# Graph attention layer: all slabs from the third row group on turned by DMA, loads in 4 KB pieces, four compare buffers

## The diff under test

From slab 32 on, every slab is turned by a DMA transpose instead of every second one. A load was half a slab per DMA, in pieces of 512 columns of one row (2 KB); two of them filled a buffer. Now one DMA of 1 MB fills a buffer with half the rows of two neighbouring slabs, in pieces of 1024 columns (4 KB), so packing a slab takes the masks of two loads. Normalizing starts one load further ahead. There are four compare buffers instead of two, and six of the packed buffers, used from slab 20 on, lie elsewhere than before.

```diff
@@ -32,17 +32,19 @@
     SLABS = NC // SC
     RING = 4
     MB = 4
-    KB = 6
+    KB = 2
+    KL = 6
     TB = 4
     DB = 4
     SIDE_BITS = (0x01010101, 0x02020202)
     STEEP = 1e30
-    IB = 2
+    IB = 4
     PB = 4
     AHEAD = 2
     PACK_LEAD = 4
     NORM_LEAD = 6
     FIRST_DMA = 32
+    FIRST_LONG = 20
     PACK_RAMP, NORM_RAMP = SLABS + 4, SLABS + 5
     C1 = D + 1
     CW = D + 2
@@ -62,17 +64,12 @@
 
 
         slabs = sb("slabs", [P, RING * SLAB], I32)
-        slab = [slabs[:, k * SLAB:(k + 1) * SLAB].rearrange("p (q h m) -> p q h m", q=2, h=2) for k in range(RING)]
+        slab = [slabs[:, k * SLAB:(k + 1) * SLAB].rearrange("p (h m) -> p h m", h=2) for k in range(RING)]
         mask_bytes = [sb(f"mask{k}", [P, SLAB], U8) for k in range(MB)]
-        mask = [m[:, :].rearrange("p (q m h) -> p q h m", q=2, h=2) for m in mask_bytes]
-        mask_ints = [m[:, :].bitcast(I32).rearrange("p (q w) -> p q w", q=2) for m in mask_bytes]
-        x_sign = sb("x_sign", [P, XR * GROUP], F32)
-        x_ints = x_sign[:, :].bitcast(I32)
+        mask = [m[:, :].rearrange("p (m h) -> p h m", h=2) for m in mask_bytes]
+        mask_ints = [m[:, :].bitcast(I32).rearrange("p (s w) -> p s w", s=2) for m in mask_bytes]
         W8 = SLAB // 8
-        assert 4 * IB * SLAB // 16 + (KB - 2) * W8 <= XR * GROUP
-        packed = [sb(f"packed{k}", [P, W8], I32)[:, :] for k in range(2)]
-        packed += [x_ints[:, IB * SLAB // 4 + k * W8:IB * SLAB // 4 + (k + 1) * W8] for k in range(KB - 2)]
-        packed_words = [m.bitcast(F16) for m in packed]
+        packed = [sb(f"packed{k}", [P, W8], I32)[:, :] for k in range(KB)]
         values = sb("values", [P, NC * 4 * C1], F16)
 
 
@@ -108,6 +105,8 @@
         ones = sb("ones", [P, P], F32)
         s_cols = [sb(f"s_cols{k}", [P, RB], F32) for k in range(2)]
 
+        x_sign = sb("x_sign", [P, XR * GROUP], F32)
+        assert IB * SLAB <= 4 * XR * GROUP
         x_nat = [x_sign[:, k * GROUP:(k + 1) * GROUP].rearrange("p (r d) -> p r d", r=RB) for k in range(XR)]
         above = [x_sign[:, :].bitcast(U8)[:, k * SLAB:(k + 1) * SLAB] for k in range(IB)]
         above_words = [x_sign[:, :].bitcast(I32)[:, k * W4:(k + 1) * W4] for k in range(IB)]
@@ -126,7 +125,8 @@
         scratch = sb("scratch", [P, 2 * RB * C1 + 6 * GROUP], F32)
         assert 2 * PB * W4 <= 2 * RB * C1 + 6 * GROUP
         first_words = scratch[:, :].bitcast(I32)
-        assert 2 * PB * W4 + DB * W8 <= NC * CW
+        assert 2 * PB * W4 + (DB + KL) * W8 <= NC * CW
+        packed += [words[:, 2 * PB * W4 + (DB + k) * W8:2 * PB * W4 + (DB + k + 1) * W8] for k in range(KL)]
         swung_words = [words[:, 2 * PB * W4 + k * W8:2 * PB * W4 + (k + 1) * W8] for k in range(DB)]
 
 
@@ -163,13 +163,13 @@
         swung = [m.bitcast(F16).rearrange("p (c w) -> p c w", c=SC) for m in swung_words]
 
         def by_dma(n):
-            return n >= FIRST_DMA and n % 2 == 1
+            return n >= FIRST_DMA
 
         def pe_turns(n):
-            return n + 1 if n < FIRST_DMA else FIRST_DMA + (n - FIRST_DMA) // 2 + 1
+            return n + 1
 
         def dma_turns(n):
-            return (n - FIRST_DMA) // 2 % DB, (n - FIRST_DMA) // 2 // DB + 1
+            return (n - FIRST_DMA) % DB, (n - FIRST_DMA) // DB + 1
 
         def turned_mask(n):
             if by_dma(n):
@@ -183,8 +183,16 @@
             else:
                 eng.wait_ge(psT_ready, pe_turns(n))
 
-        def up_to(n, lead, ramp):
-            return min(NG * SLABS, n + 1 + min(lead, AHEAD + max(0, n - ramp)))
+        def pack_slot(n):
+            return n % KB if n < FIRST_LONG else KB + (n - FIRST_LONG) % KL
+
+        def pack_slot_used_by(n):
+            if n < FIRST_LONG:
+                return n - KB
+            return n - KL if n >= FIRST_LONG + KL else -1
+
+        def up_to(n, first, lead, ramp):
+            return min(NG * SLABS, n + 1 + min(lead, first + max(0, n - ramp)))
 
         acc = [ps(f"acc{r}", [P, 512], F32) for r in range(RB)]
         p_xt = [psT[2 * k][:, :] for k in range(2)]
@@ -267,11 +275,13 @@
             eng.wait_ge(narrow_ready, 1)
             return eng.value_load(narrow[0:1, 0:1], min_val=0, max_val=1)
 
-        def load_slab(eng, n):
-            g, m, k = n // SLABS, n % SLABS, n % RING
-            for q in range(2):
-                eng.dma_start(slab[k][:, q, :, :], adj_pairs[:, 2 * g + q, :, m * SC * P:(m + 1) * SC * P]
-                              ).then_inc(slab_landed[k], 16)
+        def load_rows(eng, u):
+            g, d, q, k = u // SLABS, u % SLABS // 2, u % 2, u % RING
+            eng.dma_start(slab[k], adj_pairs[:, 2 * g + q, :, d * 2 * SC * P:(d + 1) * 2 * SC * P]
+                          ).then_inc(slab_landed[k], 16)
+
+        def packs_of(u):
+            return 2 * (u // 2) + 2
 
         block = ctx.enter_context(nc.Block())
 
@@ -289,21 +299,20 @@
                     load_x(b, k, False)
 
             for n in range(RING):
-                load_slab(sp, n)
+                load_rows(sp, n)
             with sp.If(path_of(sp) == 1):
                 sp.wait_ge(low_parts, VQ)
                 sp.wait_ge(wt_ready, 3)
                 for n in range(FIRST_DMA, NG * SLABS):
-                    if by_dma(n):
-                        slot, uses = dma_turns(n)
-                        if uses > 1:
-                            sp.wait_ge(neg_ready, n - 2 * DB + 1)
-                        sp.wait_ge(pack_ready, n + 1)
-                        sp.dma_start_transpose(swung[slot], packed_words[n % KB]).then_inc(swung_landed[slot], 16)
+                    slot, uses = dma_turns(n)
+                    if uses > 1:
+                        sp.wait_ge(neg_ready, n - DB + 1)
+                    sp.wait_ge(pack_ready, n + 1)
+                    sp.dma_start_transpose(swung[slot], packed[pack_slot(n)].bitcast(F16)).then_inc(swung_landed[slot], 16)
             with sp.Else():
                 for k in range(RING):
-                    sp.wait_ge(slab_landed[k], 32)
-                sp.wait_ge(mask_ready, AHEAD)
+                    sp.wait_ge(slab_landed[k], 16)
+                sp.wait_ge(mask_ready, AHEAD + 1)
                 sp.dma_start(adj_row, adj_rows[:, 0, :]).then_inc(row_landed, 16)
                 with sp.Fori(1, NC) as i:
                     sp.wait_ge(scores_ready, i)
@@ -433,18 +442,18 @@
             keep_s(NG - 2, 0)
             keep_s(NG - 1, 1)
 
-            def normalize(n):
-
-                act.wait_ge(slab_landed[n % RING], 32 * (n // RING + 1))
-                if n >= MB:
-                    act.wait_ge(pack_ready, n - MB + 1)
-                nc.scalar.activation(mask[n % MB], slab[n % RING], ACT.Sign).then_inc(mask_ready, 1)
-
-            def load_next(n):
-
-                if n + RING < NG * SLABS:
-                    act.wait_ge(mask_ready, n + 1)
-                    load_slab(act, n + RING)
+            def normalize(u):
+
+                act.wait_ge(slab_landed[u % RING], 16 * (u // RING + 1))
+                if u >= MB:
+                    act.wait_ge(pack_ready, packs_of(u - MB))
+                nc.scalar.activation(mask[u % MB], slab[u % RING], ACT.Sign).then_inc(mask_ready, 1)
+
+            def load_next(u):
+
+                if u + RING < NG * SLABS:
+                    act.wait_ge(mask_ready, u + 1)
+                    load_rows(act, u + RING)
 
             for m in range(AHEAD):
                 normalize(m)
@@ -452,6 +461,7 @@
             act.wait_ge(bias_ready, 2)
             nc.scalar.activation(q1[:, :], neg_t[:, :], ACT.Exp, bias=stat[:, T_NEG], scale=-1.0).then_inc(q_ready, 1)
             nc.scalar.activation(q2[:, :], neg_t[:, :], ACT.Exp, bias=stat[:, T_NEG_LEAK], scale=-LEAK).then_inc(q_ready, 1)
+            normalize(AHEAD)
 
             def factors():
 
@@ -526,7 +536,7 @@
                         store(g - 1)
                     compare(g, m, g * SLABS + m)
                     n = g * SLABS + m
-                    for i in range(up_to(n - 1, NORM_LEAD, NORM_RAMP), up_to(n, NORM_LEAD, NORM_RAMP)):
+                    for i in range(up_to(n - 1, AHEAD + 1, NORM_LEAD, NORM_RAMP), up_to(n, AHEAD + 1, NORM_LEAD, NORM_RAMP)):
                         normalize(i)
                         load_next(i - 1)
 
@@ -551,7 +561,8 @@
                     act.dma_start(out_rows[:, g * RB + r:g * RB + r + 2, :], y_out[:, r:r + 2, :]).then_inc(out_stored, 16)
 
             with act.If(path_of(act) == 1):
-                load_next(0)
+                for u in range(AHEAD):
+                    load_next(u)
                 group(0, True)
                 for g in range(1, NG):
                     group(g, False)
@@ -659,11 +670,11 @@
 
             def pack(n):
 
-                dve.wait_ge(mask_ready, n + 1)
-                if n >= KB:
-                    wait_turned(dve, n - KB)
-                low, high = mask_ints[n % MB][:, 0, :], mask_ints[n % MB][:, 1, :]
```

(13 more changed lines are left out.)

## What the kernel has to compute

```python
# x: [8192, 128] f32, adj: [8192, 8192] int32 (0 or 1), W: [128, 128], a: [256, 1]
Wh = x @ W
e = (Wh @ a[:128, 0])[:, None] + (Wh @ a[128:, 0])[None, :]
e = where(e > 0, e, 0.2 * e)
e = where(adj > 0, e, -9e15)
h = elu(softmax(e, axis=1) @ Wh)
out = layernorm(x + h, axis=-1)        # no scale or shift, eps 1e-5
```

## Where the time went without the edit

| | |
|---|---|
| time, median of three | 1086.85 us |
| the profiled execution: its time, its span | 1080.76 us, 1078.9 us |
| TensorE matmuls busy (share of the span) | 1025.2 us (95%) |
| ScalarE busy | 900.6 us (83%) |
| VectorE busy | 820.7 us (76%) |
| mean granted TensorE clock | 0.988 |
| DMA, mean over the span | 276 GB/s |
| loads of `adj`: issue to landing, median | 7.0 us |
| DMA transposes: number, issue to landing, median | 112, 7.4 to 7.9 us |

### Its profile

How to read it: one execution, slowest core, us unless ns; L and a number is a source line. 1 busy time by engine, 2 the same in 40 slices (tenths; PEclk the granted TensorE clock), 3 DMA queues, 4 the chain that set the end, 5 groups by cost and what they waited for, 6 DMA issues and landing times.

```text
span 1078.9 us, 32560 instructions
## 1 busy us (share of the span) xinstructions
PE 1025.2 (95%) x13251; PEld 965.3 (89%) x13251; DVE 820.7 (76%) x2273; ACT 900.6 (83%) x1078; POOL 179.6 (17%) x195
## 2 busy tenths in 40 slices
PE   8878889999999999999999999999999999999994
PEld 8868789999998999999999989999999999999993
DVE  4799977777877878786877777777777777687773
ACT  6779889888988888898988888898888889788831
POOL 0320012120212112021211212021211201121120
PEclk9989999999999999999999999999999999999997
DMA  5856789999999999999999999999999999999900
GB/s 150 275 181 228 251 282 377 298 305 298 299 287 315 297 259 336 310 283 318 303 294 321 261 316 307 297 296 296 302 268 333 289 313 318 295 264 319 261 22 22
DMA packets 226116, 297.89 MB, mean 276 GB/s; under 512 B 70192, under 2 KB 94896, under 8 KB 225968
## 3 DMA queue, kind: packets, MB, share of 16 engines
q10 hardware_dynamic: 154416, 272.73, 83.1%
q1 hardware_dynamic: 71552, 23.08, 11.2%
HBM read 276.89 MB, written 4.19 MB: 261 GB/s over the span
## 4 chain that ended last, share of the span: by engine, by line
PE 59%; ACT 4%; DMA 3%; issue 2%; DVE 2%; ACTq 1%; DVEq 0%; POOLq 0%; POOL 0%
PE acc L962 30%; PE acc L959 27%; DMA slabs<-in_adj_dram 3%; ACT x_sign L475 2%; PE psT L936 2%; ACTq L273 1%; ACT mask L441 1%; DVE shared L685 1%; ACT scratch L494 0%; DVE scratch L701 0%; ACT rest_part L494 0%; POOLq L53 0%; DVE scratch L809 0%; DVE scratch L817 0%; DVE scratch L832 0%
## 5 line engine op out<-in xcount | busy, mean ns | idle before, releaser
L962 PE MATMUL acc<-values,shared 128*128 128x129 f16 x7680 | 890.1, 222 | 0.0
L959 PE MATMUL acc<-values,shared 128*128 128x258 f16 x3840 | 888.4, 273 | 0.0
L962 PEld LDWEIGHTS acc<-values,shared 128*128 128x128 fp8e4 x7680 | 749.5, 98 | 50.7
L441 ACT ACTIVATE mask<-slabs 128x2048 uint8<-128x2048 int32 x256 | 486.0, 1900 | 34.9 <-DVE x_sign L666 20.5
L475 ACT ACTIVATE x_sign<-s_row,steep_t 128x512 uint8<-128x512 f32 x512 | 339.9, 711 | 98.5 <-DVE shared L685 84.3
L959 PEld LDWEIGHTS acc<-values,shared 128*128 128x128 fp8e4 x3840 | 377.6, 98 | 0.0
L672 DVE TENSOR_SCALAR x_sign<-s_row,neg_t 128x512 uint8<-128x512 f32 x512 | 271.0, 570 | 0.0
L685 DVE SCALAR_TENSOR_TENSOR shared<-psT,x_sign 128x256 int32<-128x256 int32 x256 | 96.9, 420 | 169.8 <-PE psT L936 168.1
L365 POOL TENSOR_TENSOR scratch<-mean_wh,empty 128x512 f32<-128x512 f32 x15 | 15.6, 1040 | 492.8 <-DVE rden L715 492.8
L693 DVE SCALAR_TENSOR_TENSOR shared<-psT,shared 128x256 int32<-128x256 int32 x256 | 95.5, 413 | 0.0
L685 DVE SCALAR_TENSOR_TENSOR shared<-shared,x_sign 128x256 int32<-128x256 int32 x224 | 86.7, 427 | 1.0
(11 more groups left out here) (96 smaller groups left out, 543.4 us busy)
## 6 DMA issues: line engine op xcount, KB each, us to landing
slabs<-in_adj_dram ACTq DMA_DIRECT2D x504, 512.0 KB, 7.0
x_sign<-in_x_dram SPq DMA_DIRECT2D x16, 256.0 KB, 2.9
slabs<-in_adj_dram SPq DMA_DIRECT2D x8, 512.0 KB, 7.9
scratch<-in_x_dram ACTq DMA_DIRECT2D x16, 256.0 KB, 8.6
out_dram<-scratch ACTq DMA_DIRECT2D x15, 256.0 KB, 7.3
shared<-x_sign SPq DMA_TRANSPOSE x75, 7.9
shared<-packed SPq DMA_TRANSPOSE x37, 7.4
out_dram<-scratch ACTq DMA_DIRECT2D x2, 128.0 KB, 1.9
```

The source lines that it names most:

```text
L441: nc.scalar.activation(mask[n % MB], slab[n % RING], ACT.Sign).then_inc(mask_ready, 1)
L959: mm(acc[r][:, 0:2 * C1], pos[:, at:at + P], values_of[:, 0:2, :], start=start, stop=False, skip_group_check=True)
L962: ins = mm(acc[r][:, 2 * C1:3 * C1], neg[:, at:at + P], values_of[:, k, :], start=False, stop=stop and k == 3, skip_group_check=True)
```

## Expected

The prediction took TensorE to bound the kernel, with the DMA engines about as long: 26 us of transposes saved less some 8 us for late turns and loads, 1086.9 - 18 = 1069 us, range 1057 to 1100.

## Measured

Change in run time: +37.5%.

The changed kernel takes 1496.57 us (median; 1483.76 to 1520.37) against 1085.5 us before: 1.3745 times as long (95% interval 1.3684 to 1.3805), 411 us more. The ratio goes by the three faster executions (median 1491.95 us), as that of 1520.37 us ran in a slower state. The profiled execution took 1491.95 us, its span is 1490.1 us, the mean granted clock 0.875.

A forecast was written before the change was run, and what follows sets the result against it.

The forecast's parts named there:

- TensorE sets the pace, and 112 slabs' transposes are 26 us on its path: From the third row group on, TensorE is the limit; taking 0.23 us of unhidden transposes per slab off it saves 26 us.
- A slab needs 2.8 us of the engines for the load and 0.93 us for the turn, 3.73 us in all; 4 KB pieces cut the 2.8: On the DMA engines, load plus transpose take 3.73 us a slab beside TensorE's 3.65; 4 KB pieces cut the load's 2.8 somewhat.
- 8 us for late turns and loads: DMA engines come out about as long as TensorE, so late transposes and loads take some 8 us of the 26 us gain.
- Compare buffers and earlier masks only loosen waits: Four compare buffers and earlier masks loosen waits of VectorE and ScalarE, which TensorE hardly feels; no time was given for it.
- The way to the other side, 1113 us: the extra turns find no room at a DMA share of 1.06: On the DMA engines, 104 us of further transposes don't fit, longer pieces give back half: 1086.9 - 26 + 52; chance of slower 0.22.

## Looking back

### Why the prediction was wrong

The main cause of the slowdown is two parts of the change together: loads in 4 KB pieces (a piece is one contiguous run of a row of `adj`) beside a DMA transpose, or turn, for every slab. Times in us, all with the rest of the change (load buffers that two slabs share, four compare buffers, moved packed buffers):

| | every second slab turned by DMA | every slab |
|---|---|---|
| pieces of 2 KB | 1144.3 | 1153.6 |
| pieces of 4 KB | 1196.4 | 1496.6 |

From 1144.3 us, more turns alone add about 9 us (a single execution) and longer pieces alone 52; together they add 352, some 290 more than the sum. The 4 KB pieces came in one DMA of 1 MB and the 2 KB pieces in two of 512 KB; two DMAs of 512 KB in 4 KB pieces, with every slab turned by DMA, took 1414.65 us, so of the 343 us in the last column 82 belong to the size of the DMA and 261 to the length of the piece. The other 60 us of the 411 come from the rest of the change (1144.3 against 1084.65 us before).

The steps of the prediction follow one by one. The second is read against these lines of the kernel before, in 400–1000 us (queue: packets, MB, share of 16 engines' time; DMA issues: count, size, us to landing):

```profile
q10 hardware_dynamic: 95300, 169.38, 93.7%
q1 hardware_dynamic: 42489, 10.24, 10.9%
...
slabs<-in_adj_dram ACTq DMA_DIRECT2D x313, 512.0 KB, 7.4
...
shared<-x_sign SPq DMA_TRANSPOSE x53, 8.0
shared<-packed SPq DMA_TRANSPOSE x26, 7.6
```

- *TensorE sets the pace, and 112 slabs' transposes are 26 us on its path.* The bound was right. With the loads left out from slab 40 on the changed kernel took 1067.97 us, 16 us under the kernel before on that chip (1083.78 us). So TensorE did give time back, if less than 26 us, and loads beside turns are what took it away.
- *A slab needs 2.8 us of the engines for the load and 0.93 us for the turn, 3.73 us in all; 4 KB pieces cut the 2.8.* This is the step that failed. I took the load's price from a stretch without turns and the turn's from a kernel with half as many, and added them. The lines of the kernel before already contradict it: beside turns for half the slabs the load queue's packets took 3.6 us a slab (93.7% of 600 us over 313 half slabs, the few transfers of x and the output included), not 2.8, a turn 0.83 us (10.9% over 79 turns), and yet TensorE set the pace at 3.8 us a slab. The time that packets take depends on what runs beside them. The turn's price was near the mark wherever one of the two parts was missing: 0.73 us without loads, 0.76 us beside 2 KB pieces (18.3% of 600 us over 145). Beside 4 KB pieces with every slab turned it was 1.9 us, and the load's packets took 4.4 us a slab, against 3.6 us with 2 KB pieces (87.5% of 600 us over 144 slabs). The pace was 5.6 us a slab. Longer pieces raised the price that they were to cut, though not for most packets: the median 4 KB packet took 159 ns and the median 2 KB packet 84 ns in these two kernels, while the means were 265 and 110 ns.
- *8 us for late turns and loads.* Far too little. A turn landed in 19.7 us in place of 10.0 with 2 KB pieces. VectorE then waited 232 of 600 us for turns and packed later, so ScalarE waited 156 us for packings and loaded later: the two kinds of DMA came to wait for each other through the compute engines.
- *Compare buffers and earlier masks only loosen waits.* Wrong for what came with them: with 2 KB pieces and every second turn back on TensorE the kernel still took 60 us more than before, ScalarE waited 105 of 600 us for packings (23 before), and TensorE 3.9 us at each group's edge (0.9 before). The diff's `packs_of`, by which a mask waits for two packs, was in view and went into no term. That this wait alone costs the 60 us isn't shown: with every slab turned by DMA and the loads left out, ScalarE waited 77.6 us for packings and TensorE only 1.5 us at an edge; with loads in 2 KB pieces put back TensorE's wait was 5.6 us.
- *The way to the other side, 1113 us: the extra turns find no room at a DMA share of 1.06.* Right in direction, mis-sized: it gave each turn its old price of 0.93 us, and the price doubled; it had longer pieces give time back, and they raised the load's price too.

How longer pieces raise the price is argued, not shown. A turn is about 540 packets, 33 or 34 on each of 16 engines. If each of them stands behind one load packet, a turn needs by estimate 33 x (96 + 22) ns = 3.9 us beside 2 KB pieces and 33 x (216 + 57) ns = 9.0 us beside 4 KB pieces (mean packets of the two queues). The measured pace with every slab turned by DMA was 600 / 145 = 4.1 us and 5.6 us; under 9.0 us, since a slab brings only 16 load packets of 4 KB to an engine. That alternation fits the direction of the landing times, but not their size: with every second slab turned by TensorE a turn landed in 7.0 us beside 2 KB pieces and in 9.3 us beside 4 KB pieces, 2.3 us apart where the estimate has 5.1. The Trainium skill, page "DMA: Bandwidth & Descriptors", section "Queues, rings and completion order", says that each engine goes round-robin between its queues, a whole packet at a time. A turn's landing in 2.5, 10.0 and 19.7 us without loads, with 2 KB and with 4 KB pieces is in line with it, though the profile's packets need not be the page's. Alternation alone doesn't explain why a turn's packet itself grows from 22 to 57 ns on average. The trace shows that most packets don't: the median is 18 ns in both, but with 4 KB pieces 13% last over 100 ns and hold 72% of the packets' time (with 2 KB pieces 0.7% last so long). More than half of these 13% lie between 100 and 200 ns, and a 4 KB load packet has a median of 159 ns. The shares add up to 1.13, so some of that time is overlap of the two queues in the record; what the engine does in it stays open. Whether more turns in flight would have hidden the delay stays open too: with eight buffers for turns instead of four the kernel took 1437.52 us, but only about four turns were in flight.

In the Trainium skill, page "DMA: Bandwidth & Descriptors", section "Bandwidth", the advice is to batch DMAs to 1 MiB or more for at least 75% of peak, from loads that GpSimd issued. Without turns beside them the traces don't decide it (382 GB/s in 160–170 us with 1 MB loads, 374 before with 512 KB; 324 and 361 over 150–180 us, with TensorE busy throughout). Beside a turn for every slab the kernel's time decides otherwise: 1496.6 us with one DMA of 1 MB, 1414.65 us with two of 512 KB in the same pieces, 1153.6 us with two in 2 KB pieces.

The mean granted clock of 880–1000 us was 0.84 against 1.00 before the change. TensorE had gaps then, busy 81.7 of 120 us; with the loads left out it was busy 117.0 us and the clock was 1.00. The clock lengthens TensorE's work, but it is low only in the kernel with the gaps.

### What to carry to other kernels

Prices of two kinds of DMA, each measured apart, did not add up here: before moving work to a queue of small packets, compare the length of the packets that it will share the engines with, and size the pieces of the bulk load to the small transfers beside it. A DMA share above 1 with falling GB/s, and a small transfer's landing time at several times what it needs alone, were the signs here. When a producer's unit no longer matches the consumer's (a buffer freed only after two steps), cost the new wait separately; here it was worth up to 5.6%, together with the other buffer changes.

### What the runs showed of the hardware

- A DMA transpose of a 128 x 512 fp16 tile within on-chip memory, one for every slab, lands in 2.5 us without the loads, in 10.0 us beside loads of 1 MB per slab in 2 KB pieces and in 19.7 us beside 4 KB pieces (medians).
- With eight buffers for turns instead of four, SyncE stood up to 13.8 us in a single issue of a DMA transpose (median 3.5 us; 1.2 us with four buffers and no loads), and about four turns were in flight: the issue itself can hold back the engine that issues.
- With 2 KB pieces and half the turns, TensorE waited 3.3 us at the edge between two groups of rows, and the granted clock of that 8 us stretch was 0.82, after 1.00 in the one before. From 0.8 us after TensorE went on, and for 3.2 us, the step of three matmuls took 0.43 us instead of 0.23, the lower of the two clock levels (1.2 instead of 2.4 GHz): some 1.5 us on top of the gap, which so cost more than its length. The lines at either side of the gap, and some from the longer steps (start us, us, engine, line, operation):

```profile
464.72 0.28 PE L976 MATMUL acc<-values,shared 128*128 128x129 f16 x2
468.28 0.22 PE L949 MATMUL psT<-ident_h,shared 128*128 128x128 f16 x1 [3.28 <-DVE scratch L714]
...
469.63 0.42 PE L973 MATMUL acc<-values,shared 128*128 128x258 f16 x1
469.84 0.42 PE L976 MATMUL acc<-values,shared 128*128 128x129 f16 x2
470.06 0.42 PE L973 MATMUL acc<-values,shared 128*128 128x258 f16 x1
```
